# A vision tower with routed experts on one core: another spread of the expert weight loads, an earlier sigmoid, and the first expert products between two transposes

## The diff under test

Of the 16 weight parts, `first_part(t)` is the first that step t issues. Before, it is min(2t, t + 6): steps 0 to 5 issue two parts each, steps 6 to 9 one each. After, it is 3 + t + max(0, t - 7): three parts are issued ahead of step 0 (one after the first copy of transposed patches, two after the second), steps 0 to 6 issue one each and steps 7 to 9 two each. On SP the rows of tile t-2 are stored ahead of the load of the patches of tile t+4. On DVE the two instructions of alpha(t-2) stand ahead of `h1_moments(t-1)`, no longer behind `xn_norm(t-1)`, and alpha of the last tile stands in the middle of the routing, no longer behind the seven `row_hot` instructions. On PE the products `up(0, 0)` of the second phase stand ahead of the transpose `zn_turn(1)`.

```diff
--- before.py
+++ after.py
@@ -346,6 +346,8 @@
             return ((0, n // 16 * 16), (n // 16 * 16, n))
 
         PARTS = 2
+        X_AHEAD = 4
+        LEAD_PARTS = 2 * EXPERTS - (TILES - 1) - (X_AHEAD - 1)
         DVE_HOTS = 7
         V_COPIES = 16 * PER_TILE * PARTS
 
@@ -406,10 +408,10 @@
             load_x(3)
             for t in range(TILES):
                 stack_values(t)
-                if t + 4 < TILES:
-                    load_x(t + 4)
                 if t >= 2:
                     store_rows(t - 2)
+                if t + X_AHEAD < TILES:
+                    load_x(t + X_AHEAD)
             sp.wait_ge(s_zp, TILES)
             sp.wait_ge(s_h, TILES)
             sp.dma_start(b2_sb[:, :, :].rearrange("p e n -> p (e n)"), expert_b2.partition_broadcast(P)).then_inc(s_b2, 16)
@@ -632,7 +634,7 @@
 
             def first_part(t):
 
-                return min(2 * t, t + 2 * EXPERTS - (TILES - 1))
+                return LEAD_PARTS + t + max(0, t - (TILES - X_AHEAD))
 
             def load_expert(n):
                 e = n % EXPERTS
@@ -680,7 +682,10 @@
 
             nc.scalar.activation(smax[:, 0:1], half_col[:, :], ACT.Exp)
             x_out(0)
+            load_expert(0)
             x_out(1)
+            for n in range(1, first_part(0)):
+                load_expert(n)
             h_out(0)
             act.wait_ge(s_attn_w, 16 * 4)
             act.wait_ge(s_bq, 1)
@@ -985,8 +990,8 @@
 
             pe.wait_ge(s_w, 16 * 2 * EXPERTS)
             zn_turn(0)
+            up(0, 0)
             zn_turn(1)
-            up(0, 0)
             up(0, 1)
             pe.wait_ge(s_expert, 1)
             for t in range(SLOT_TILES):
@@ -1182,6 +1187,8 @@
                     x_moments(t + 2)
                 if t + 1 < TILES:
                     h_moments(t + 1)
+                if t >= 2:
+                    alpha(t - 2)
                 if t > 0:
                     h1_moments(t - 1)
                 if t + 1 < TILES:
@@ -1189,8 +1196,6 @@
                 softmax_in(t)
                 if t > 0:
                     xn_norm(t - 1)
-                if t >= 2:
-                    alpha(t - 2)
                 if t > 0:
                     keep_affinity(t - 1)
 
@@ -1240,6 +1245,7 @@
             then(nc.vector.tensor_tensor(r_cmp[:, :, :], total[:, :].unsqueeze(2).to_broadcast(shape),
                                          wide(win_rows[:, :], shape, 1), ALU.is_gt))
             then(nc.vector.tensor_reduce(n_tiles[:, :], r_cmp[:, :, :], AX.X, ALU.add))
+            alpha(TILES - 1)
             beside(nc.vector.tensor_tensor(last_place[:, :], place[0:TT, :, end], p_last[0:TT, 0:EXPERTS], ALU.add))
             then(nc.vector.tensor_tensor_scan(tile_end[:, :], ones[:, 0:EXPERTS], n_tiles[:, :], 0.0,
                                               ALU.mult, ALU.add))
@@ -1264,7 +1270,6 @@
             for t in range(DVE_HOTS):
                 nc.vector.tensor_scalar(row_hot[0:TT, t, :], c("iota", TT), slot_row[0:TT, t:t + 1], None,
                                         ALU.is_equal).then_inc(s_rowhot, 1)
-            alpha(TILES - 1)
 
             dve.wait_ge(s_slotp, 1)
             nc.vector.tensor_scalar(gather_all[:, :], p_slot, 1.0, 0.0, ALU.subtract, ALU.max).then_inc(s_route, 1)
```

## The program it belongs to

```python
h = _L0_tok_ref(x, ...)                       # layernorm, patches @ W + bias, layernorm, positions
h = concatenate([cls_tok, h], axis=1)         # (32, 38, 256)
h = h + _L0_attn_ref(_layernorm(h), W, b)     # 16 heads of 16, causal softmax
h = h + _L0_ffn_ref(_layernorm(h), ...)
# _L0_ffn_ref, with x of shape (1216, 256):
aff = x @ centroids.T
assign = argmax(aff, axis=1)
alpha = sigmoid(aff at assign)
# for the token's own expert e:
hid = relu(_layernorm(x, ln_g[e], ln_b[e]) @ w1[e].T + b1[e])   # 256 -> 1024
y = x + hid @ w2[e].T + b2[e]                                    # 1024 -> 256
out = alpha * y + (1 - alpha) * x
```

## Where the time went without the edit

| | before |
|---|---|
| time, median of 3 (lowest to highest) | 299.46 us (297.92 to 302.14) |
| profiled execution: its own time / its span | 298.13 us / 296.3 us |
| granted TensorE clock, mean | 0.894 |
| PE busy | 245.8 us (83%) |
| DVE busy | 190.3 us (64%) |
| POOL busy | 153.1 us (52%) |
| ACT busy | 103.9 us (35%) |
| chain that ended last | PE 68%, issue 10%, POOL 10%, DVE 6%, DMA 3% |
| weight loads, issue to landing | 16 of 1024 KB, median 5.5 us |

### Profiler output for the unedited kernel

One profiled execution on the slowest core, in us unless ns is written; L12 is line 12 of the kernel. 1 busy time (PEld: TensorE's weight loads), 2 busy tenths in 40 slices (PEclk: granted clock), 3 DMA queues, 4 the chain that ended last, 5 costly groups with the idle time before them and its releaser, 6 DMA issues.

```text
span 296.3 us, 10000 instructions
## 1 busy us (share of the span) xinstructions
PE 245.8 (83%) x3847; PEld 198.2 (67%) x3847; DVE 190.3 (64%) x448; ACT 103.9 (35%) x375; POOL 153.1 (52%) x284
## 2 busy tenths in 40 slices
PE   1988995999199979999696521999999999999960
PEld 1866884887188767887584410987777887877840
DVE  2656772787078847777827686457777887777431
ACT  1113433254015433454343100444444444444400
POOL 2166674964396587789844238204444444443111
PEclk9999998799669978999976555799999999999996
DMA  6931767396638666365364103201111111210000
GB/s 203 216 101 43 273 208 284 101 310 234 211 90 306 217 237 203 116 205 189 89 214 172 57 22 99 83 2 55 42 47 41 47 45 56 59 50 18 29 6 0
DMA packets 14810, 36.91 MB, mean 125 GB/s; under 512 B 2984, under 2 KB 8571, under 8 KB 12588
## 3 DMA queue, kind: packets, MB, share of 16 engines
q10 hardware_dynamic: 2736, 17.88, 17.5%
q1 hardware_dynamic: 10364, 13.69, 15.4%
q0 software_dynamic: 1664, 4.71, 5.3%
HBM read 31.21 MB, written 5.52 MB: 124 GB/s over the span
## 4 chain that ended last, share of the span: by engine, by line
PE 68%; issue 10%; POOL 10%; DVE 6%; DMA 3%; POOLq 1%; ACT 0%; ACTq 0%; DVEq 0%
PE ps L964 17%; PE ps L978 15%; PE ps L758 7%; PE ps L851 6%; PE ps L782 4%; PE ps L816 3%; POOL kblk L460 3%; PE ps L774 3%; PE ps L742 2%; PE ps L880 2%; PE ps L831 2%; DMA ln<-in_ln_gb 2%; PE ps L950 2%; POOL rstd L432 1%; DMA rows<-token_rows,gather_all 1%
## 5 line engine op out<-in xcount | busy, mean ns | idle before, releaser
L722 ACT ACTIVATE hidT<-ps,cur 128x64 f32<-128x64 f32 x208 | 45.4, 330 | 66.1 <-PE ps L964 64.7
L964 PEld LDWEIGHTS ps<-zT,w_cur 128*64 128x64 f32 x1664 | 52.3, 142 | 2.3 <-issue 0.7
L964 PE MATMUL ps<-zT,w_cur 128*64 128x64 f32 x1664 | 52.6, 226 | 0.2 <-issue 0.2
L978 PE MATMUL ps<-w_sb,hidT 128*64 x208 | 49.4, 382 | 2.4 <-DVE w_cur L1298 2.4
L981 PE MATMUL ps<-w_cur,hidT 128*64 128x256 f32 x208 | 49.5, 382 | 0.0
L561 POOL COPY cur<-cols_sb 128x12 f32 x26 | 17.1, 665 | 49.9 <-DVE yout L1332 47.6
L978 PEld LDWEIGHTS ps<-w_sb,hidT 128*64 128x64 f32 x208 | 26.6, 137 | 16.0 <-issue 4.7
L1289 DVE COPY w_cur<-w_sb 128x2048 f32 x26 | 31.8, 1225 | 6.9 <-PE ps L964 5.1
L460 POOL TENSOR_TENSOR kblk<-kT,head_in_half 128x152 f32<-128x152 f32 x66 | 27.7, 453 | 10.1 <-ACT kT L609 10.1
L851 PE MATMUL ps<-vblk,probT 114*64 114x51 f32 (+3 forms) x528 | 22.6, 242 | 11.7 <-issue 11.7
L758 PE MATMUL ps<-tokw,xT 128*114 128x256 f32 x132 | 30.8, 383 | 0.4 <-ACT xT L595 0.4
(11 more groups left out here) (142 smaller groups left out, 406.2 us busy)
## 6 DMA issues: line engine op xcount, KB each, us to landing
w_sb<-in_w ACTq DMA_DIRECT2D x16, 1024.0 KB, 5.5
xin<-in_x SPq DMA_DIRECT2D x32, 108.0 KB
vstack<-value_rows SPq DMA_DIRECT2D x33, 96.0 KB
token_rows<-rowbuf SPq DMA_DIRECT2D x10, 227.5 KB
value_rows<-values SPq DMA_DIRECT2D x11, 112.0 KB
b_sb<-in_expert_b SPq DMA_DIRECT2D x1, 1024.0 KB, 5.6
tokw_in<-in_tok_w ACTq DMA_DIRECT2D x1, 768.0 KB, 3.9
vstack<-value_rows SPq DMA_DIRECT2D x33, 18.0 KB
```

The lines of the kernel that those rows point to most:

```text
L722: nc.scalar.activation(hidT[:, t % 2, k, w * WIN:(w + 1) * WIN], p_hid[w][:, k * WIN:(k + 1) * WIN], ACT.Relu, bias=cur[:, t % RING, w, 2 ...
L964: ins = nc.tensor.matmul(p_hid[w][lo:lo + WIN, m * WIN:(m + 1) * WIN], w1_cur[:, w, k, m * P + lo:m * P + lo + WIN], zT[:, t % 2, k, w * W ...
L978: nc.tensor.matmul(p_down[t % 2][0:WIN, :], hidT[:, t % 2, k, 0:WIN], w2_sb[:, bass.ds(e, 1), k, :].rearrange("p e n -> p (e n)"), start=k ...
```

## On the chip

Change in run time: -5.0%.

| | before | after |
|---|---|---|
| time, median of 4 | 300.80 us (297.92 to 304.21) | 285.24 us (283.85 to 290.75) |
| ratio after / before | | 0.950, 95% interval 0.937 to 0.962 |
| profiled execution: its own time / its span | 298.13 us / 296.3 us | 284.33 us / 282.5 us |
| granted TensorE clock, mean | 0.894 | 0.919 |
| PE / DVE / POOL busy | 245.8 / 190.3 / 153.1 us | 238.0 / 187.3 / 153.7 us |

The kernel became 5% faster.

A forecast was written before the change was run, and what follows sets the result against it. TensorE was taken to bound first-phase steps, about 10.5 us each, except at stalls for stacked values. 17 less 4.5 plus 2.7 is about 15 us, of which 14 were taken: 285.5 us, range 278 to 294.

The forecast's parts named there:

- A step without a wait: First phase: a step costs what TensorE needs, about 10.5 us at full clock, except where attend finds no stacked values.
- The stalls: First phase, ahead of attend: three TensorE waits, 11.7 us, plus about 6 us of lowered clock, near 17 us, expected to go.
- The give-back: First phase: three parts load while first values make their way, steps 7 to 9 carry two; 4 to 5 us lost.
- steps 7 to 9 with two parts each: Late first phase: two weight parts a step without a patch load, counted in the 4 to 5 us for one or two stalls.
- the earlier alpha within a step: First phase, VectorE: alpha placed earlier in a step lies beside attend and costs nothing.
- The last alpha: Passage to the experts: moved earlier, adds about 0.4 us to routing, takes 2.2 us from the wait; 1.7 us net gain.
- the 2.2 us taken from the wait: First gather: had indices at 176.24 but started at 178.44, held by a late last store; this wait was to go.
- The first expert products: Passage to the experts: they no longer wait for the second gather and its transpose; 1 us gained.
- the expert phase: Second phase, after the passage: claimed to stay as it is, with no change in time.
- the 2.7 us of the passage: Passage to the experts: total gain claimed, 1.7 us net from the earlier last alpha plus 1 us from the first products.
- The way to the slower side: Lead parts delay first values, doubled parts in steps 7 to 9 make three equally long stalls; near 302 us; slower: chance 0.05.

## Review

### Why the prediction was right

The main cause of the measured outcome: with two weight parts of 1 MB a step, the stacked values came back late in three steps, TensorE stood idle for 11.7 us and ran at a lower clock behind each wait; with one part a step in steps 0 to 6 these waits do not occur. From the first values written to the last, the kernel took 126.13 us before and 104.57 us after. With the old spread alone put back into the changed kernel it took 126.61 us, and the kernel 299.29 us; with the new spread alone put into the kernel before it took 109.60 us.

Point by point:

- A step without a wait was said to cost what TensorE needs, about 10.5 us. It did: 10.56 us.
- The stalls were said to cost near 17 us: 11.7 us of waiting and 6 us of lowered clock behind the two longer ones. The mechanism was right and the size too low. The three steps with a stall took 16.69, 19.54 and 15.81 us, 20.4 us over three times 10.56 us. Less 11.7 us of waiting, 8.7 us are the lowered clock: 5.4 us behind the two longer waits, near the forecast, and 3.3 us behind the shortest, 1.97 us, which was left out of the sum. Behind it the granted clock was 0.66 for 9.9 us, as this window of the kernel before shows (us, busy of PE, PEld, DVE, ACT, POOL, PEclk, DMA share, GB/s):

```profile
106.40:116.30 9.90, 9.88 (x104) 8.07 (x106) 6.57 (x14) 1.98 (x4) 9.20 (x20) 0.66 0.51 151
```

The whole stretch became 21.6 us shorter; the other 1.2 us are about what its last step lost, 11.33 us at a clock of 0.85 before and 9.97 us at 1.00 after.
- The give-back was put at 4 to 5 us, in one or two stalls for stacked values. At the start alone it measured 7.9 us, in a place that was not named. The lead parts fill the DMA engines (their mean busy share from 12 to 24 us went from 0.42 to 1.00), and the small loads of centroids and expert columns at the end of the other queue landed 18.6 us after issue and not 9.8 us. TensorE waited 7.3 us for them, ahead of step 0, which does not use them. With no part ahead of step 0 the first values were written at 24.97 us; with only the wait moved behind step 0, at 24.95 us, but just 3.9 us of the 8 us stayed, since the patches and the first stacked values came late instead.
- That steps 7 to 9 with two parts each may stall was right, and it is the part that varies. In the profiled execution of the result TensorE waited 2.5 us, ahead of the last attend, and that cost nothing that shows: from the last values to the list of gather indices it took 26.06 us, and 26.02 and 26.01 us in two executions without this wait. When the same kernel was profiled again, TensorE waited 2.2 us in an earlier step, with a lowered clock behind it, and the step took 15.1 us; in a variant the wait was 6.4 us. With these parts moved behind the steps there was no such wait, and the kernel took 283.3 us against 288.0 us.
- That the earlier alpha within a step costs nothing holds up to the last values: with the new spread alone, without the earlier alpha and the new order on SyncE, that stretch took 109.60 us, and 109.61 us with them. From there to the list it does not hold for the two edits together: 24.1 and 24.7 us without them, 25.7 to 26.1 us in seven profiles with them. This term, 1.2 us beside the 0.25 us of the last alpha, stood in no sum, and its cause stays open.
- The last alpha, ahead of the rest of the routing, was said to bring 1.7 us net. The first gather came 1.09 us after its list and not 2.37 us, and the routing grew by 0.25 us (5.82 to 6.07 us from the window counts to the list): 1.0 us. The step that fell short is the 2.2 us taken from the wait: without the store GpSimd still took 1.09 us from the list to the gather.
- The first expert products, ahead of the second transpose, were said to bring 1 us more. They start earlier, but from the first transpose to the second tile's products the kernel took 8.63 us after and 8.70 us before, and 8.2 to 8.4 us in the variants with this order. The second transpose now stands behind products that took 3.69 us at a granted clock of 0.50, VectorE scales its result at 174.75 and copies the next weights only after that, and the second tile's products wait for this copy. Most of the 1 us was given back at this hand-over.
- That the expert phase stays was right: 105.27 and 105.32 us.

The forecast total was 14 us; the profiled executions differ by 13.8 us and the medians by 15.6 us. The mechanism of the main gain was foreseen, but the total was met by luck, since errors of size cancel. The forecast was 17 less 4.5 plus 2.7 us. The profiles show 21.6 us from the stalls and the clock, less 7.9 us at the start, less 1.4 us on the way to the list, plus 1.6 us from the list to the second tile's products. So the stalls were put 4.6 us too low and the loss at the start 3.4 us, and of the 2.7 us of the passage hardly anything was left: 0.2 us in these two profiles, and the edits beside the spread brought 0.1 us with the old spread (296.3 and 296.2 us) and nothing with the new one (287.2 us both). The way to the slower side, three stalls in steps 7 to 9, did not come: each profile of the change has one stall there.

### What to carry to other kernels

When a bulk load shares the DMA engines with a short round trip that every step waits for, spread it so that each step carries an equal part: two parts a step cost 21.6 us here, one part none. Price a stall with the lowered clock behind it (8.7 us beside 11.7 us of waiting), but look at each: a wait of 1.97 us had 3.3 us of it behind it, and in the kernel with the centroids behind step 0 a wait of 2.36 us was followed by 8 us at a clock of 1.00. Before moving bulk loads to the front, look at what small loads stand at the end of the other queue and who waits for them: here the start came 7.9 us later, and moving the one wait that was not needed won back 3.9 us. Try small edits without the large one: the three small ones here looked like 1.6 us at the passage and were worth 0.1 us or nothing in the whole of the profiles that differ in them alone.

### What the runs showed of the hardware

Two small loads landed late beside the bulk of another queue. The expert columns, 48 KB, were issued at 11.07 us, ahead of the first weight part at 11.95 us, and still landed 18.6 us later with three lead parts in flight against 9.8 us without. The Trainium skill, DMA: Bandwidth & Descriptors, section Queues, rings and completion order, says that each DMA engine serves the queues it has work for in turn, packet by packet. The landing times agree with that as far as they go, for an earlier issue on one queue did not shield the load from the other queue.

Some VectorE instructions are stretched while GpSimd works. The same comparison of 114x80 elements took 0.24 us in the profiled execution of the change and 0.96 us when it was profiled again. In the timelines, first the execution in which GpSimd is idle at that time,

```profile
144.85 0.24 DVE L1211 TENSOR_TENSOR r_val<-aff_all,r_min 114x80 f32<-114x80 f32 x1
145.12 0.24 DVE L1212 TENSOR_TENSOR r_val<-r_val,tab 114x80 f32<-114x80 f32 x1
```

then the one in which it is not:

```profile
150.34 1.57 POOL L487 TENSOR_TENSOR vblk<-vstack,tab 114x768 f32<-114x768 f32 x1
...
151.06 0.96 DVE L1211 TENSOR_TENSOR r_val<-aff_all,r_min 114x80 f32<-114x80 f32 x1
151.88 0.72 POOL L473 TENSOR_TENSOR rowbuf<-h,xn 114x256 f32<-114x256 f32 x1
152.05 0.65 DVE L1212 TENSOR_TENSOR r_val<-r_val,tab 114x80 f32<-114x80 f32 x1
```

Each of the two ends within 0.12 us of the end of GpSimd's instruction: 152.02 against 151.91 us, and 152.70 against 152.60 us. The Trainium skill, SBUF — State Buffer, section SBUF: two separate sides, says that a VectorE instruction with two inputs in SBUF and a GpSimd instruction that reads SBUF exclude each other for a whole instruction; these ends agree with it.
